# Expert 0's values copied whole by ScalarE, the sigmoid on ScalarE, and a new order beside the expert runs

## The chip, the cores and the metric

The kernel runs on all 8 cores of one Trainium2 chip. Each core computes two of the 16 sequences, with no exchange between cores. The metric is the device time, in microseconds, of the slowest core. Engines are named as in the profile: PE (TensorE; PEld is its weight load), DVE (VectorE), ACT (ScalarE), POOL (GpSimd) and SP (SyncE, which issues the DMAs).

## The reference, cut to what matters

```python
x = x + 0.5 * ffn(layernorm(x))          # L0_ffn
x = x + mixer(layernorm(x))              # recurrence, then softmax attention
x = x + 0.5 * ffn(layernorm(x))
x = x + 0.5 * experts(layernorm(x))      # L1_ffn
x = x + gla(layernorm(x))                # L1_attn
x = x + 0.5 * experts(layernorm(x))

def experts(x):                          # 8 heads, 8 experts, causal
    gates = sigmoid(x @ w_gate); sel = argmax(gates)      # one expert per token and head
    gm = one_hot(sel) * gates
    values = einsum('bhne,ehdk,bnd->bhnk', gm, value_experts, x)
    out = softmax(mask(q @ k.T * SCALE)) @ values
    return einsum('bhne,ehkd,bhnk->bhnd', gm, output_experts, out).sum(heads)

def gla(x):
    g = log_sigmoid(x @ Wg1 @ Wg2 + bg2) / 16
    S[t] = exp(g[t]) * S[t-1] + outer(k[t], v[t]);  o[t] = q[t] @ S[t] * D**-0.5
    o = rms_norm(o) * g_norm_w
    return (o * silu(x @ Wg)) @ Wo
```

## The kernel before

A core holds its two sequences (256 tokens of 128 channels each, as two tiles of 128 tokens) in SBUF. Each engine has one stream of instructions written out ahead of time; the engines meet through semaphores alone.

The experts are evaluated four times, in "runs" 0 to 3: sequences A and B in the first expert layer, then A and B in the second. A run has three parts.

- **Head**: `score_rows` computes the attention scores of a pair of heads, `largest` (DVE, L1293) takes row maxima, ACT takes the exponentials (L1214). In between, `expert_values(j)` computes with three matmuls (L1117 to L1119) what expert `ORDER[j]` gives for one tile, all heads, in one of two PSUM banks, and `select(j)` (DVE, L1281) copies into `values` those heads and tokens whose one-hot mask names the expert. There are 16 steps j: 8 experts by 2 tiles. A bank is free for step j + 2 once step j is copied. Then PE turns the probabilities (L1143) and ACT scales them (L1223).
- **Weigh** (L1156): probabilities by values, on PE, after the last `select`.
- **Output stage**: DVE multiplies the result by coefficients (L1318) that went through DRAM and back by DMA, then for g = 0 to 15 it writes `picked[g % 3]` (L1326) and PE multiplies it by two experts' output matrices (`expert_outputs`, L1170). There are three `picked` buffers, so DVE can be up to three steps ahead. The run ends with `x_done` (L1331).

Other work is put beside these runs as Python generators. A generator yields a point, and `beside.until(point)` in a run's code issues its instructions up to that point: points 1 to 8 are the head's first half (one for each h), 9 to 16 its second, 17 follows weigh, and 18 + g follows output step g. Tables give the points of each stage on each engine: `GLA_AT` for the linear attention of A beside run 1 and of B beside run 2, `END_AT` and `FFN_AT` for the end of B's mixer and its FFN beside run 0 (points have 100 added there), `FRONT_AT` for the `following` run's norm, gates, queries and keys, inside the output stage. Run 3 has nothing beside it.

The linear attention beside runs 1 and 2 goes: statistics and norm (L164, L174 on POOL, L183), turn (L198), `nT` (ACT, L640), its projections (L1376 to L1381, L427), `v_parts` split by ACT (L437) and DVE (L444), four chunks of products and scans on DVE (L465, L476), two products on POOL (`all_prod`, L485), sums on PE (L495), the gate's sigmoid as `1 / (1 + exp(-g))` (exp on ACT, add on POOL at L1473, reciprocal on DVE at L1502), then the norm, the gate and the output projection (L1412, L1417), added to x at L1514.

## Time and profile before

| | us |
|---|---|
| median of 3 runs (lowest, highest) | 295.28 (295.25, 295.62) |
| the profiled execution, its own time | 296.38 |
| its slowest core's span (core 1) | 294.6 |
| its fastest core's span (core 0) | 290.0 |
| busy on core 1: PE, DVE, ACT, POOL | 262.6, 213.0, 124.7, 56.9 |
| one exponential on ACT (L1214), mean; two a head | 0.444 |

The span runs from a core's first to its last instruction. Within core 1, run 0 ends at 142.3 us, run 1 at 198.2, run 2 at 254.5 and run 3 at 292.3. Busy shares are means over stretches with different limits; which engine was waited for must be read in each stretch.

### The profile page before, as it was taken

To read this page: it belongs to the slowest core of one execution; us is meant where nothing else is said; L and a number is where in the kernel's file an instruction comes from. 1 tells how busy PE (TensorE), PEld (TensorE's weight loads), DVE (VectorE), ACT (ScalarE), POOL (GpSimd) and SP (SyncE) were. 2 spreads that over 40 slices of the span, in tenths; PEclk is the share of its full clock that TensorE was granted. 3 is DMA by queue.
4 is the path that set the end of the run, shared out by engine and by line. 5 is a ranking of instruction groups with operands and counts; after the bars stand their busy time and mean duration, and the time that the engine had idled before them with its cause. 6 is when DMAs were issued, how large, how long until landed. Compare 5 with 4: busy or idle time off the path is not lost.

```text
span 294.6 us, 5158 instructions; the slowest of 8 cores (290.0 to 294.6 us)
## 1 busy us (share of the span) xinstructions
PE 262.6 (89%) x1933; PEld 198.7 (67%) x1933; DVE 213.0 (72%) x532; ACT 124.7 (42%) x356; POOL 56.9 (19%) x57
## 2 busy tenths in 40 slices
PE   8878799998799998789999788799987969999896
PEld 6556576447655566789767457796764759867696
DVE  2648978938396547575869987579698966797683
ACT  2154365832578971013378411215971104377000
POOL 5222005991100000120000441200035121000000
PEclk9999999999999999699999999999998999999999
DMA  7994000000009320000191200005702000066200
GB/s 170 321 334 174 0 2 0 3 0 2 0 4 200 88 75 0 2 0 2 22 238 33 72 2 2 0 0 129 164 5 72 0 0 2 23 163 140 57 2 18
DMA packets 7433, 18.57 MB, mean 63 GB/s; under 512 B 944, under 2 KB 4464, under 8 KB 7152
## 3 DMA queue, kind: packets, MB, share of 16 engines
q1 hardware_dynamic: 7408, 18.24, 23.7%
q8 instruction: 15, 0.25, 0.4%
q14 instruction: 10, 0.08, 0.1%
HBM read 17.81 MB, written 0.43 MB: 62 GB/s over the span
## 4 chain that ended last, share of the span: by engine, by line
PE 51%; DVE 27%; issue 7%; POOL 6%; ACT 5%; DMA 3%; POOLq 0%; SPq 0%; DVEq 0%; ACTq 0%
PE bank L1170 14%; DVE all_states L476 5%; PE bank L191 4%; PE bank L1117 4%; PE bank L809 3%; DVE mixer_vaug L1281 3%; PE bank L1119 3%; PE bank L1118 3%; DVE all_turned_place L1326 2%; PE bank L793 2%; DVE all_norm L183 2%; POOL all_rstd L174 2%; PE bank L1102 2%; PE bank L1100 2%; POOL all_prod L485 2%
## 5 line engine op out<-in xcount | busy, mean ns | idle before, releaser
L1281 DVE COPY_PREDICATED mixer_vaug<-moe_onehot,bank 128x512 f32<-128x512 uint32 x64 | 45.1, 728 | 15.9 <-PE bank L1119 15.7
L1170 PE MATMUL bank<-all_pack_moe_o,all_turned_place 128*128 128x128 f32 x352 | 46.8, 283 | 4.3 <-DVE all_turned_place L1326 4.0
L1170 PEld LDWEIGHTS bank<-all_pack_moe_o,all_turned_place 128*128 128x128 f32 x352 | 43.4, 197 | 6.3 <-issue 3.5
L191 PE MATMUL bank<-all_clock_rows 128*128 128x256 bf16 x275 | 38.5, 288 | 1.1 <-POOL all_clock_rows L239 1.1
L1326 DVE TENSOR_TENSOR all_turned_place<-moe_masks,mixer_probs 128x512 f32<-128x512 bf16 x44 | 30.7, 716 | 12.1 <-PE bank L1170 11.9
L1117 PE MATMUL bank<-all_experts_high,moe_n_high 128*128 128x512 f32 x64 | 30.7, 480 | 4.2 <-DVE mixer_vaug L1281 4.1
L191 PEld LDWEIGHTS bank<-all_clock_rows 128*128 128x128 bf16 x275 | 26.8, 103 | 9.6 <-issue 2.9
L1214 ACT ACTIVATE mixer_probs<-mixer_probs,moe_minus_max 128x128 f32<-128x128 f32 x64 | 28.3, 444 | 5.9 <-DVE moe_minus_max L1293 5.8
L476 DVE TENSOR_TENSOR_SCAN all_states<-all_decay,all_states 128x256 f32<-128x256 f32 x32 | 27.5, 899 | 0.0
L1223 ACT ACTIVATE all_turned_place<-bank,moe_top_gate 128x256 f32<-128x256 f32 x64 | 23.2, 418 | 10.0 <-PE bank L1143 9.8
L174 POOL TENSOR_TENSOR all_rstd<-all_var_eps,all_minus_half 128x2 f32<-128x2 f32 x12 | 8.8, 731 | 90.9 <-DVE all_var_eps L169 90.7
L1119 PE MATMUL bank<-all_experts_high,moe_n_low 128*128 128x512 f32 x64 | 25.5, 398 | 0.0
L1118 PE MATMUL bank<-all_low_moe_v,moe_n_high 128*128 128x512 f32 x64 | 25.2, 394 | 0.0
L1170 PE MATMUL bank<-all_pack_moe_o,moe_picked 128*128 128x128 f32 x160 | 22.5, 286 | 1.7 <-DVE moe_picked L1326 1.4
L1170 PEld LDWEIGHTS bank<-all_pack_moe_o,moe_picked 128*128 128x128 f32 x160 | 20.3, 199 | 2.6 <-DVE moe_picked L1326 2.6
L1117 PEld LDWEIGHTS bank<-all_experts_high,moe_n_high 128*128 128x128 f32 x64 | 12.0, 188 | 13.2 <-DVE mixer_vaug L1281 9.9
L485 POOL TENSOR_TENSOR all_prod<-all_states,all_qT 128x1024 f32<-128x1024 f32 x6 | 14.2, 2373 | 30.3 <-DVE all_states L476 30.3
L1293 DVE CUSTOM_DVE_ANT_0 mixer_probs<-bank,all_pack_moe_masks 128x128 f32<-128x128 f32 x64 | 19.0, 355 | 1.0 <-PE bank L1102 0.6
L1326 DVE TENSOR_TENSOR moe_picked<-moe_masks,mixer_probs 128x512 f32<-128x512 bf16 x20 | 15.0, 751 | 2.3 <-PE bank L1170 1.6
L1143 PE MATMUL bank<-all_pack_ffn,mixer_probs 128*128 128x128 f32 x96 | 16.2, 278 | 0.2
L1143 PEld LDWEIGHTS bank<-all_pack_ffn,mixer_probs 128*128 128x128 f32 x96 | 11.4, 140 | 5.7 <-ACT all_turned_place L1223 2.7
L1119 PEld LDWEIGHTS bank<-all_experts_high,moe_n_low 128*128 128x128 f32 x64 | 12.1, 189 | 2.8
(212 smaller groups left out, 440.4 us busy)
## 6 DMA issues: line engine op xcount, KB each, us to landing
moe_masks<-masks_out SPq DMA_DIRECT2D x32, 256.0 KB, 6.2
all_pack_moe_v<-in_moe_v SPq DMA_DIRECT2D x1, 2048.0 KB, 16.7
all_pack_moe_o<-in_moe_o SPq DMA_DIRECT2D x1, 2048.0 KB, 22.4
moe_coefs<-coefs_out SPq DMA_DIRECT2D x8, 256.0 KB, 4.1
all_pack_mix_back<-in_mix_back SPq DMA_DIRECT2D x1, 640.0 KB, 8.9
all_pack_moe_front<-in_moe_front SPq DMA_DIRECT2D x1, 608.0 KB, 11.2
all_pack_mix_front<-in_mix_front SPq DMA_DIRECT2D x1, 581.5 KB, 7.0
all_pack_gla<-in_gla SPq DMA_DIRECT2D x1, 520.5 KB, 22.9
```

What stands on the lines that cost most here:

```text
L191: pe.matmul(k.bank[bank][:, T:2 * T], k.clock_rows[:, 0:P], k.clock_rows[:], start=fresh, stop=True, skip_group_check=True)
L476: dve.tensor_tensor_scan(s.M[:, e, :], s.decay[:, n, :], s.kv[:, e, :], 0.0, ALU.mult, ALU.add).then_inc(s.scan_done, 1)
L485: eng.tensor_tensor(s.prod[:, e, :], s.M[:, e, :], s.qT[:, n, :].unsqueeze(1).broadcast_to([P, D // 2, T]), ALU.mult).then_inc(s.prod_read ...
L1117: pe.matmul(out, high, k.experts_high[:, e, :], start=True, stop=False)
L1118: pe.matmul(out, high, k.experts_low[:, e, :], start=False, stop=False)
L1119: pe.matmul(out, low, k.experts_high[:, e, :], start=False, stop=True).then_inc(s.experts_ready, 1)
L1143: ins = pe.transpose(s_banks[h % 2][:, b * P:(b + 1) * P], s.probs[:, h, b * P:(b + 1) * P], w["ident"])
L1170: ins = pe.matmul(acc[:, t * C:(t + 1) * C], s.picked[g % 3][:, j, t * P:(t + 1) * P], w["moe_o"][:, p, e + j, :], start=(g == 0 and j == ...
L1214: ins = act.activation(s.probs[:, h, at], s.probs[:, h, at], ACT.Exp, scale=-1.0, bias=s.minus_max[:, h, t:t + 1], accum_out=s.sums[:, t * ...
L1223: ins = act.activation(s.probsT[:, h, at], s_banks[h % 2][:, at], ACT.Copy, scale=s.top_gate[:, t * EH + h:t * EH + h + 1])
L1281: dve.copy_predicated(s.values[:, t, :, :], s.onehot[:, t, :, e:e + 1].bitcast(U32).broadcast_to([P, EH, EK]), e_banks[j % 2][:, :].rearra ...
L1326: dve.tensor_tensor(s.picked[g % 3], s.masks[:, p, e:e + 2, :], s.oT[:, p, :].unsqueeze(1).broadcast_to([P, 2, T]), ALU.mult).then_inc(s.p ...
```

## The change

- In runs 1 to 3, ACT copies the two tiles of expert 0's values whole into `values` (a plain copy, not predicated); the later experts' predicated copies overwrite whatever they own. DVE leaves out `select(0)` and `select(1)` there.
- Where there is no bias (the linear attention), the two 128x256 products of a chunk become one of 128x512.
- The sigmoid's add on POOL and reciprocal on DVE become a logarithm and an exponential on ACT: `exp(-ln(1 + exp(-g)))`.
- `kT` and `qT` are copied before `z` is read, with a semaphore of their own.
- All tables get other points, some of them halves; `until(AT_HEAD + 2p - 0.5)` is new in the head, after a pair's scores and maxima. `COEFS_AT` is 1 instead of 2 in runs 1 and 2.

```diff
-GLA_AT = {"tensor": (3, 5, 6, 7, 8, 9, 11, 12, 14, 17, 18, 22, 23), "scalar": (3, 3, 5, 6, 6, 7, 12, 20, 20, 27, 30),
-          "pool": (2, 8, 13, 13, 14, 14, 14), "vector": (0, 1, 6, 8, 10, 12, 13, 16, 20, 22, 24)}
+GLA_AT = {"tensor": (2.5, 4, 4.5, 6.5, 7, 8, 10, 11, 13, 16, 17, 22, 23), "scalar": (2, 3, 4, 4, 4, 5, 17, 17, 20, 20, 27),
+          "pool": (0, 4, 12, 12, 17, 17, 21), "vector": (0, 0.5, 4.5, 7, 8, 10, 12, 20, 22, 25)}
...
-END_AT = {"tensor": (115, 116, 117), "scalar": (116,), "vector": (115, 118)}
...
+END_AT = {"tensor": (114, 115, 116), "scalar": (115,), "vector": (114, 116)}
...
@@ def outer_and_scan
+    if v_bias is None:
+        dve.tensor_tensor(s.kv[:, 2 * chunk:2 * chunk + 2, :], v_bank[:, :].rearrange("p (e t) -> p e t", t=T),
+                          s.kT[:, n, :].unsqueeze(1).broadcast_to([P, 2, T]), ALU.mult).then_inc(s.kv_done, 2)
...
@@ def moe_tensor (the same line stands in moe_vector, after largest)
+        beside.until(AT_HEAD + 2 * p - 0.5)
...
@@ def moe_scalar
+    if r:
+        for j in range(TILES):
+            act.wait_ge(s.experts_ready, of(r, j + 1, SEL))
+            act.activation(s.values[:, j, :, :].rearrange("p h e -> p (h e)"), k.bank[E_BANKS[j % 2]][:, :],
+                           ACT.Copy).then_inc(s.selected, 1)
...
@@ def moe_vector
-            select(h)
+            if r == 0 or h >= TILES:
+                select(h)
...
@@ def gla_scalar
-    act.activation(s.gate[:], x[:, 0:TILES * C], ACT.Copy)
-    act.activation(s.gate_exp[:], x[:, 0:TILES * C], ACT.Exp, scale=-1.0).then_inc(s.gate_exp_ready, 1)
+    chain.link(act.activation(s.gate_exp[:], x[:, 0:TILES * C], ACT.Exp, scale=-1.0))
+    act.activation(s.gate[:], x[:, 0:TILES * C], ACT.Copy).then_inc(s.gate_exp_ready, 1)
+    chain.link(act.activation(s.gate_exp[:], s.gate_exp[:], ACT.Ln, bias=1.0))
+    act.activation(s.gate_exp[:], s.gate_exp[:], ACT.Exp, scale=-1.0).then_inc(s.sigmoid_ready, 1)
```

The first place is DVE in run 1, from the predicated copies of steps 4 and 5 to the first coefficient product. `all_states` are the recurrence's products and states, `moe_coef` the coefficients. Before:

```order
L1281 COPY_PREDICATED mixer_vaug<-moe_onehot,bank 128x512 x2
L1309 RECIPROCAL moe_coef<-moe_sums 128x16
L1310 TENSOR_TENSOR moe_coef<-moe_coef,moe_top_gate 128x16
L465 TENSOR_TENSOR all_states<-bank,all_kT 128x256 x2
L476 SCALAR_TENSOR_TENSOR all_states<-all_decay,all_states 128x256 x2
L1281 COPY_PREDICATED mixer_vaug<-moe_onehot,bank 128x512 x2
L465 TENSOR_TENSOR all_states<-bank,all_kT 128x256 x2
L476 SCALAR_TENSOR_TENSOR all_states<-all_decay,all_states 128x256 x2
L1281 COPY_PREDICATED mixer_vaug<-moe_onehot,bank 128x512
L465 TENSOR_TENSOR all_states<-bank,all_kT 128x256 x2
L476 SCALAR_TENSOR_TENSOR all_states<-all_decay,all_states 128x256 x2
L1281 COPY_PREDICATED mixer_vaug<-moe_onehot,bank 128x512 x3
L1502 RECIPROCAL mixer_qk<-mixer_qk 128x256
L1318 TENSOR_TENSOR mixer_probs<-bank,moe_coefs 128x512
```

And now:

```order
L1289 COPY_PREDICATED mixer_vaug<-moe_onehot,bank 128x512
L1319 RECIPROCAL moe_coef<-moe_sums 128x16
L1320 TENSOR_TENSOR moe_coef<-moe_coef,moe_top_gate 128x16
L1289 COPY_PREDICATED mixer_vaug<-moe_onehot,bank 128x512
L463 TENSOR_TENSOR all_states<-bank,all_kT 128x512
L476 SCALAR_TENSOR_TENSOR all_states<-all_decay,all_states 128x256 x2
L1289 COPY_PREDICATED mixer_vaug<-moe_onehot,bank 128x512 x2
L463 TENSOR_TENSOR all_states<-bank,all_kT 128x512
L476 SCALAR_TENSOR_TENSOR all_states<-all_decay,all_states 128x256 x2
L1289 COPY_PREDICATED mixer_vaug<-moe_onehot,bank 128x512 x4
L1328 TENSOR_TENSOR mixer_probs<-bank,moe_coefs 128x512
```

The last scans now stand ahead of four predicated copies instead of three, and the reciprocal ahead of the first coefficient product is gone.

The second place is PE at the end of run 0's head, where the mixer's end of sequence B (L869, L879, L886) stands beside the run. Before:

```order
L869 MATMUL bank<-all_pack_ffn,mixer_oT 128x128 x8
L1143 MATMUL bank<-all_pack_ffn,mixer_probs 128x128 x3
L1117 MATMUL bank<-all_experts_high,moe_n_high 128x512
L1118 MATMUL bank<-all_low_moe_v,moe_n_high 128x512
L1119 MATMUL bank<-all_experts_high,moe_n_low 128x512
L879 MATMUL bank<-all_pack_ffn,mixer_on 128x128 x2
L1156 MATMUL bank<-all_turned_place,mixer_vaug 64x256 x2
```

And now:

```order
L879 MATMUL bank<-all_pack_ffn,mixer_on 128x128 x2
L1143 MATMUL bank<-all_pack_ffn,mixer_probs 128x128 x3
L1117 MATMUL bank<-all_experts_high,moe_n_high 128x512
L1118 MATMUL bank<-all_low_moe_v,moe_n_high 128x512
L1119 MATMUL bank<-all_experts_high,moe_n_low 128x512
L886 MATMUL bank<-all_pack_mix_back,mixer_onT 128x128 x2
L1156 MATMUL bank<-all_turned_place,mixer_vaug 64x256 x2
```

Each of the three steps stands one step of the head earlier, and L886 is ahead of weigh instead of behind it.

The third place is ACT at the start of run 1: the norm copy for the linear attention is L640, the exponentials are L1214 before and L1220 now. Before:

```order
L1209 ACTIVATE moe_masksT<-bank 64x256
L1214 ACTIVATE mixer_probs,moe_sums<-mixer_probs,moe_minus_max 128x128
L1214 ACTIVATE mixer_probs,moe_sums<-mixer_probs,moe_minus_max 128x256
L1214 ACTIVATE mixer_probs,moe_sums<-mixer_probs,moe_minus_max 128x128
L1214 ACTIVATE mixer_probs,moe_sums<-mixer_probs,moe_minus_max 128x256
L1214 ACTIVATE mixer_probs,moe_sums<-mixer_probs,moe_minus_max 128x128
```

And now:

```order
L1210 ACTIVATE moe_masksT<-bank 64x256
L1214 ACTIVATE mixer_vaug<-bank 128x512 x2
L1220 ACTIVATE mixer_probs,moe_sums<-mixer_probs,moe_minus_max 128x128
L1220 ACTIVATE mixer_probs,moe_sums<-mixer_probs,moe_minus_max 128x256
L1220 ACTIVATE mixer_probs,moe_sums<-mixer_probs,moe_minus_max 128x128
L1220 ACTIVATE mixer_probs,moe_sums<-mixer_probs,moe_minus_max 128x256
L1436 ACTIVATE gla_minus_bg<-all_pack_gla 128x1
L640 ACTIVATE all_nT<-bank 128x256
```

Two whole copies come ahead of the first exponentials, and the norm copy follows the second head's exponentials instead of the third's.

## Rows read from the trace of the kernel before

**Rows 1.** Spans of the cores and their mean granted PE clock.

```profile
core 1: 294.6 us, clock 0.983
core 7: 290.5 us, clock 1.000
```

**Rows 2.** The end of each run (L1331), of core 1, then core 7.

```profile
L1331 DVE SCALAR_TENSOR_TENSOR all_x<-bank,all_x x4: 424/425/425, 141.9 to 291.9; 128x256 f32<-128x256 f32 x4
...
L1331 DVE SCALAR_TENSOR_TENSOR all_x<-bank,all_x x4: 424/424/425, 138.6 to 287.8; 128x256 f32<-128x256 f32 x4
```

**Rows 3.** Core 1, one stretch: busy PE, PEld, DVE, ACT, POOL; granted clock, DMA.

```profile
122.00:127.00 5.00, 5.00 (x27) 5.00 (x27) 1.81 (x3) 0.38 (x1) 0.00 (x0) 0.55 0.00 0
```

**Rows 4.** Timeline of PE, run 0's output stage, core 1: start, length, engine, line.

```profile
117.98 1.16 PE L1170 MATMUL bank<-all_pack_moe_o,all_turned_place 128*128 128x128 f32 x8 [1.22 <-DVE all_turned_place L1326]
120.52 2.07 PE L1170 MATMUL bank<-all_pack_moe_o,moe_picked 128*128 128x128 f32 x8 [1.38 <-DVE moe_picked L1326]
...
126.81 1.06 PE L1170 MATMUL bank<-all_pack_moe_o,moe_picked 128*128 128x128 f32 x8
```

**Rows 5.** The same steps on core 7.

```profile
120.15 1.16 PE L1170 MATMUL bank<-all_pack_moe_o,moe_picked 128*128 128x128 f32 x8 [1.38 <-DVE moe_picked L1326]
...
123.60 1.06 PE L1170 MATMUL bank<-all_pack_moe_o,moe_picked 128*128 128x128 f32 x8
```

**Rows 6.** Timeline of DVE, run 0 from the first coefficient product, core 1.

```profile
114.04 0.69 DVE L1318 TENSOR_TENSOR mixer_probs<-bank,moe_coefs 128x512 f32<-128x512 f32 x1 [1.26 <-PE bank L1156]
...
118.51 0.60 DVE L183 TENSOR_SCALAR all_norm<-all_x,all_mean_var,all_rstd 128x128 f32<-128x128 f32 x2 [0.58 <-POOL all_rstd L174]
```

**Rows 7.** Timeline of DVE, run 1's head and first outputs, core 1.

```profile
151.33 0.72 DVE L1281 COPY_PREDICATED mixer_vaug<-moe_onehot,bank 128x512 f32<-128x512 uint32 x1 [1.03 <-PE bank L1119]
153.65 0.69 DVE L444 TENSOR_TENSOR all_v_parts<-bank,all_v_parts 64x512 fp32r<-64x512 f32 x1 [1.59 <-ACT all_v_parts L437]
...
156.74 0.74 DVE L465 TENSOR_TENSOR all_states<-bank,all_kT 128x256 f32<-128x256 f32 x2
157.39 1.27 DVE L476 TENSOR_TENSOR_SCAN all_states<-all_decay,all_states 128x256 f32<-128x256 f32 x2
158.56 1.34 DVE L1281 COPY_PREDICATED mixer_vaug<-moe_onehot,bank 128x512 f32<-128x512 uint32 x2
...
169.79 0.73 DVE L1281 COPY_PREDICATED mixer_vaug<-moe_onehot,bank 128x512 f32<-128x512 uint32 x1 [0.42 <-PE bank L1119]
171.43 1.75 DVE L1502 RECIPROCAL mixer_qk<-mixer_qk 128x256 f32<-128x256 f32 x1 [0.90 <-POOL mixer_qk L1473]
173.10 0.63 DVE L1318 TENSOR_TENSOR mixer_probs<-bank,moe_coefs 128x512 f32<-128x512 f32 x1
```

**Rows 8.** Timeline of POOL and of ACT in run 1's head, core 1.

```profile
168.20 2.37 POOL L485 TENSOR_TENSOR all_prod<-all_states,all_qT 128x1024 f32<-128x1024 f32 x1 [3.64 <-DVE all_states L476]
...
153.02 0.60 ACT L437 ACTIVATE all_v_parts<-bank 128x512 fp32r<-128x512 f32 x1 [0.22 <-PE bank L427]
```

**Rows 9.** Timeline of PE, run 1 from weigh to run 2's scores, core 1.

```profile
170.58 2.39 PE L1156 MATMUL bank<-all_turned_place,mixer_vaug 128*64 128x128 f32 x28 [0.24 <-DVE mixer_vaug L1281]
172.90 0.64 PE L495 MATMUL bank<-all_prod,all_pack_mix_back 128*32 128x256 f32 x8
174.69 1.13 PE L1170 MATMUL bank<-all_pack_moe_o,all_turned_place 128*128 128x128 f32 x8 [1.15 <-DVE all_turned_place L1326]
...
186.05 0.41 PE L198 MATMUL bank<-all_pack_ffn,all_norm 128*128 128x128 f32 x2 [1.26 <-DVE all_norm L183]
...
197.64 0.49 PE L1100 MATMUL bank<-moe_kT,moe_qT 64*128 64x128 f32 x4
```

**Rows 10.** Timeline of DVE in run 3, core 1: its longest wait.

```profile
275.67 0.69 DVE L1318 TENSOR_TENSOR mixer_probs<-bank,moe_coefs 128x512 f32<-128x512 f32 x1 [2.03 <-DMA moe_coefs<-coefs_out]
```

**Rows 11.** Timeline of PE in run 3's head, core 1: one step of its second half.

```profile
266.80 0.48 PE L1117 MATMUL bank<-all_experts_high,moe_n_high 128*128 128x512 f32 x1
...
267.83 0.48 PE L1117 MATMUL bank<-all_experts_high,moe_n_high 128*128 128x512 f32 x1
```

More of the change, by code:

```diff
@@ L1278, in select @@
         dve.wait_ge(s.experts_ready, of(r, j + 1, SEL))
-        if j >= TILES:
+        if r and j < 2 * TILES:
+            dve.wait_ge(s.selected, of(r, TILES, SEL))
+        elif j >= TILES:
             dve.wait_ge(s.selected, of(r, j - TILES + 1, SEL))
@@ L1301, in moe_vector @@
         largest(2 * p + 1)
+        beside.until(AT_HEAD + 2 * p - 0.5)
         for h in (2 * p, 2 * p + 1):
-            select(h)
+            if r == 0 or h >= TILES:
+                select(h)
             beside.until(AT_HEAD + h)
@@ L1432, in gla_scalar @@
     yield at[2]
+    act.wait_ge(s.qk_psum, n + 1)
+    act.activation(s.kT[:, n, :], v[:, T:2 * T], ACT.Copy)
+    act.activation(s.qT[:, n, :], v[:, 0:T], ACT.Copy).then_inc(s.qkT_ready, 1)
+    yield at[3]
     act.wait_ge(s.qkz_ready, n + 1)
```

38 lines of the change are left out of this document (14 added, 24 removed).

## The prediction

> **What bounds the kernel now.** I read the spans of the cores first. Core 7 ran at full granted clock throughout and took 290.5 us; core 1, the slowest, had 0.983 on average and took 294.6 [rows 1]. The ends of the runs say where the difference arose: run 0 ended at 141.9 on core 1 and at 138.6 on core 7, a gap of 3.3 us out of the final 4.1 [rows 2]. On core 1 the granted clock is 0.55 between 122 and 127, a stretch almost wholly at the 1.2 GHz level [rows 3]. The PE timeline there shows two waits for DVE, 1.22 and 1.38 us, and then an output step (eight records) of 2.07 us [rows 4] where core 7, after the same 1.38 us wait, takes 1.16 [rows 5]. From step 2 to step 5 core 1 takes 126.81 - 120.52 = 6.29 us and core 7 takes 123.60 - 120.15 = 3.45, so the low clock cost core 1 2.84 us. The waits themselves cost every core.
>
> In run 1's head the DVE timeline is nearly without gaps: waits of 1.03 us for values, 1.59 for ACT's `v_parts`, 0.42, then 0.90 for POOL ahead of the reciprocal [rows 7]. So DVE's own queue sets the head, and POOL and PE hang behind its last scans. The output stage that follows is PE's: 24.5 us from 173.10 to 197.64, in which PE waits 1.15 us for the first `picked` and 1.26 us for the next norm [rows 9]. Run 2 repeats run 1. Run 3, with nothing beside it, is PE's in its head: a step of its second half takes 267.83 - 266.80 = 1.03 us, with no wait printed on PE [rows 11]; then DVE waits 2.03 us for the coefficients' DMA [rows 10].
>
> **The change part by part.**
>
> *Run 0, the mixer's end earlier.* Before, the first coefficient product starts at 114.04, after a wait for weigh, and the norm is applied at 118.51 after a wait for POOL, with only two `picked` written ahead of it; PE starves meanwhile [rows 6, 4]. Now L886 stands ahead of weigh, so DVE adds x and does the statistics (about 1.4 us) while weigh runs, in the 1.26 us that it waited. L886 moved ahead of weigh (0.5 us of PE) lets the first product start only at about 114.35, 0.3 later. After it: product 0.66, step 0 written 0.61, norm 0.6 (POOL's power runs beside the first two), step 1, second product, step 2. Step 0's matmuls start at 115.75 and take 0.9, step 1 at 116.95, step 2 at 118.3. Before, step 2 started at 120.52 on core 1 and 120.15 on core 7. After step 2 the turn and FFN matmuls come (about 0.5), then steps 3 and 4, ending at 121.5; step 5 started at 126.81. That is 5.3 us on core 1, 2.84 of it clock, so 2.5 on a core at full clock. The next run's norm now comes behind one more output step too; for that I take 0.7, about half of the 1.26 us that PE waits for the same norm in run 1 [rows 9]. Run 0: 3.2 us at full clock, 6.0 on core 1. Bounds: 0.7 (only the wait for the norm shrinks, if L886 waits for ACT and delays weigh as much as it gains) to 3.8 (both waits of 1.22 and 1.38 and the 1.26 in front).
>
> *Whole copies on ACT in runs 1 to 3.* Two predicated copies take 1.34 us [rows 7], some 0.61 each in a dense queue, so 1.22 us leave DVE in each run. ACT has no such copy into `values` before; the nearest row is `v_parts`, 128x512 from PSUM, 0.60 [rows 8], so 1.2 us ahead of the first exponentials. They are done while ACT waits for the first maxima or push the first exponentials back, but the norm copy now stands behind two heads' exponentials instead of three (a head's two take 0.89, by the mean in the table), so `nT` comes about 0.9 earlier.
>
> *What it does to the chain in runs 1 and 2.* I walk it with the rows' durations. `nT` is 0.9 earlier, and its projections follow it without the expert step of about 0.7 us of PE that stood between (1.03 less the turning [rows 11]): L444 can start 1.6 earlier, at 152.05. DVE has little left to do until then and waits about 3.3 us, 0.7 more than the 1.03 + 1.59 = 2.62 of now: the cover that the predicated copies gave is gone. From L444 to the last scan DVE has what it had plus two predicated copies less one (the table puts four, not three, behind the last scans): 0.61 more. Last scan: 168.20 - 1.60 + 0.61 = 167.2. POOL's product 2.37 [rows 8], the sums now ahead of weigh 0.6, weigh's first half 1.4 (half of 2.8; 28 of its 32 records take 2.39 [rows 9]): the first coefficient product starts at 171.6. Before it was 173.10 [rows 7], because the reciprocal (1.75 after a 0.90 wait for POOL) stood ahead of it. So 1.5 us. Bounds: 0 (L444 no earlier, and the sums delay weigh) to 2.7 (the waits of 1.03 and 1.59 filled as well). I take 1.5, nearer to the walk.
>
> *The sigmoid.* 1.75 us leave DVE and POOL's add goes; ACT gets a logarithm and an exponential, 0.4 each by its neighbours, at a point where ACT waits for the sums. Its gain is within the 1.5.
>
> *One product of 512 for two of 256.* Two take 157.39 - 156.74 = 0.65 us; a 128x512 product from PSUM takes 0.63 [rows 7], and the scan must now wait for the whole of it. I cost it at 0; bounds -0.1 to +0.1 for each of eight. The Trainium skill (VectorE: DVE Perf Modes, the section on the TRN2 errata) gives a PSUM-source operation 120 cycles plus one per element at 0.96 GHz and says that a large tile pays the fixed part once. By that estimate each merging saves 0.125 us, 1.0 us over both runs; the rows show that two neighbours without a wait overlap, and I keep 0.
>
> *The output stage of runs 1 and 2.* L1514 now comes behind `picked` 7 instead of 6, and the next norm behind output step 8. PE has one more step (0.89 us) to do in the 1.26 us wait [rows 9], and one step less afterwards. I take 1.5 us for the stage: the 1.26, and 0.24 for DVE being one `picked` further ahead when it waits for x. Bounds 0 to 1.8. Together 3.0 us a run, 6.0 for both.
>
> *Run 3.* DVE saves 1.22 us where PE is the bound, and the DMA of the coefficients still ends last. ACT's copies use its own waits. 0.1 us; bounds -0.6 (ACT delays the last exponentials, so the coefficients) to +0.6.
>
> *Sum.* At full clock 3.2 + 6.0 + 0.1 = 9.3 us: core 7 would take 290.5 - 9.3 = 281.2. The slowest core stood 4.1 above it; 2.84 of this is run 0's low clock, which should go with its waits. I leave the remaining 1.3 and add 0.9 for a new drop elsewhere, since PE is thinner in the head: 283.4. The profiled execution's own time was 1.8 above its span (296.38 against 294.6), giving 285.2, and the median of the runs shown is 1.1 below that execution: 284.1. I say 284.0.
>
> **The rivals.**
>
> *B, the head gives nothing.* ACT's copies and the long ACT block (`kT`, `qT`, `z`, split, logarithm, without exponentials in between) arrive at the same time as before, and DVE waits for what it no longer has to do. For it: DVE already waits 1.59 us there for ACT. Against it: the norm copy is a head earlier, and the reciprocal goes in any case. Then runs 1 and 2 gain 1.5 each instead of 3.0: 287.0.
>
> *C, the clock.* Run 0's drop stays or reappears in runs 1 and 2. For it: drops hit only some cores and places. Against: the longest waits go. It adds 2.84 for one drop: 286.8, with two 289.7.
>
> *D, slower.* Between the first chunk and weigh, 13.5 us, DVE paces PE: two chunks now stand one predicated copy apart, each pausing PE by about 1 us. PE has about 9.2 us of work at full clock there. If that stretch ran at the 1.2 GHz level, it would take 18.4, and weigh 2.8 more: 4.9 + 2.8 = 7.7 us a run, 15.4 for both, 299.4. It decides from about 11 us of such loss, so only if both runs drop for nearly their whole stretch. Waits of up to 1.3 us did not bring core 7's clock down. The Trainium skill (TensorE: Matmul & The Clock Gate, the section on PSUM-queue cycling) describes such a loss: short idle times between groups of matmuls make the clock alternate between its levels. By that rule D would cost most where PE is fed bank by bank, as here; core 7's rows with a clock of 1.000 under the same feeding speak against it.
>
> *E, no change.* The gains are real but the slowest core is set by waits I have not seen, as a stalled semaphore order between PE's new half points and ACT. It would need 9 us of them: about 294.5.
>
> **How the numbers follow.** Forecast 0.60, B 0.20, C 0.12, D 0.04, E 0.04. The range runs from 280.0 (upper bounds in part: run 0 3.8, runs 1 and 2 4.5 each, less the drop I added) to 289.0 (B with a drop, or C with nearly two), leaving out D and E and a little at each end. This kernel's measurements tell about 0.2% (0.6 us) from no change. Faster: all of A, B, C and half of E, 0.94; same 0.02; slower 0.04.
>
> **What would show it.** In the changed profile: in run 0 the second output step follows the first without a wait over 0.5 us and the granted clock there is 1.00 on every core; in run 1, L444 starts about 10 us after the statistics (before 11.3) and the first coefficient product about 29.3 us after them (before 30.8); no PE wait over 0.5 us at the turn of the next norm; run 3 as long as before within 0.6. The forecast is wrong if DVE's waits in run 1's head sum to 4.5 us or more, if weigh waits for POOL's second product by over 1 us, or if a core shows a mean clock below 0.97.

## The result: faster by 1.1%, outside the range

The changed kernel takes 292.87 us (median of 4 runs, 292.36 to 293.89); the kernel before takes 295.45 in the same comparison. The ratio of the compared executions is 0.9887, with an interval from 0.9852 to 0.9921 (the two medians alone give 0.9913, inside it). The prediction was 284.0 us with a range from 280 to 289, so the sign was right and the size was not: 2.6 us came of the 11.3 that were expected. The profiled execution took 292.71 us. In the later experiments many executions, or single pairs of cores in them, show a low clock over more than half of the span and are left out, so some comparisons rest on one or two executions and have no interval; there I go by the lengths of the runs inside one execution, which repeat within 0.1 us at full clock where the coefficients come in time.

The spans first. In the changed kernel the slowest core is core 3:

```profile
core 1: 288.9 us, clock 0.982
...
core 3: 290.9 us, clock 0.965
```

All cores now lie between 288.9 and 290.9, with mean clocks from 0.965 to 0.982. Before, core 7 had a clock of 1.000 and 290.5 us [rows 1]. So the fastest core won 1.1 us (290.0 to 288.9) and the slowest 3.7. Where they were won and lost follows from the starts of `x_done` (L1331 before, L1341 now), which end each run. Before, core 1 is the slowest [rows 2]; of core 3 now:

```profile
L1341 DVE SCALAR_TENSOR_TENSOR all_x<-bank,all_x x4: 425/425/425, 136.8 to 288.2; 128x256 f32<-128x256 f32 x4
```

From the timelines of DVE I took all four starts on every core:

| us | before, all cores | now, all cores | forecast |
|---|---|---|---|
| end of run 0 | 138.1 to 138.9 at full clock (four cores), 141.1 to 141.9 (four) | 135.2 to 136.8 | -3.2 at full clock, low clock gone |
| length of run 1 | 55.85 to 55.90 (two cores 57.0) | 56.4 to 57.3 | -3.0 |
| length of run 2 | 56.32 to 56.35 | 57.1 to 57.5 | -3.0 |
| length of run 3 | 37.0 (five cores; others up to 37.8) | 37.0 | -0.1 |

On the slowest cores this is -5.0, +1.1, +1.0 and -0.8, together the 3.7 us. Run 0 did about what was forecast. Runs 1 and 2 were to give 6.0 us and cost 2.1 instead. The question is what they lost.

**Run 0.** DVE on core 3, then PE: start, length, engine and line, with the wait in brackets.

```profile
115.16 0.69 DVE L1328 TENSOR_TENSOR mixer_probs<-bank,moe_coefs 128x512 f32<-128x512 f32 x1
...
116.49 0.60 DVE L183 TENSOR_SCALAR all_norm<-all_x,all_mean_var,all_rstd 128x128 f32<-128x128 f32 x2
...
116.72 2.18 PE L1170 MATMUL bank<-all_pack_moe_o,all_turned_place 128*128 128x128 f32 x16 [0.38 <-DVE all_turned_place L1336]
118.74 0.38 PE L198 MATMUL bank<-all_pack_ffn,all_norm 128*128 128x128 f32 x2
```

The norm follows the first `picked` without a wait for POOL, and the two PE waits of 1.22 and 1.38 us [rows 4] have become one of 0.38. The granted clock is 1.00 here on all eight cores. The median end of run 0 of the four full-clock cores moved from 138.5 to 135.9 (median of all cores), 2.7 us.

**Run 1's head.** DVE on core 3, from the values' second part to the first coefficient product:

```profile
147.20 0.69 DVE L444 TENSOR_TENSOR all_v_parts<-bank,all_v_parts 64x512 fp32r<-64x512 f32 x1 [1.12 <-ACT all_v_parts L437]
...
150.91 0.67 DVE L463 TENSOR_TENSOR all_states<-bank,all_kT 128x512 f32<-128x512 f32 x1
151.69 1.27 DVE L476 TENSOR_TENSOR_SCAN all_states<-all_decay,all_states 128x256 f32<-128x256 f32 x2
...
156.24 1.67 DVE L1320 TENSOR_TENSOR moe_coef<-moe_coef,moe_top_gate 128x16 f32<-128x16 f32 x1
...
162.91 0.75 DVE L1289 COPY_PREDICATED mixer_vaug<-moe_onehot,bank 128x512 f32<-128x512 uint32 x1 [1.45 <-PE bank L1119]
...
170.32 0.69 DVE L1328 TENSOR_TENSOR mixer_probs<-bank,moe_coefs 128x512 f32<-128x512 f32 x1 [1.36 <-PE bank L1156]
```

The first part went as forecast: `x_done` to L444 is 147.20 - 136.83 = 10.37 us, where core 1 before needed 153.65 - 141.85 = 11.80 [rows 7; `x_done` in the timeline]; in run 2 it is 10.12 for 11.79. What follows did not. From L444 to the first coefficient product it was 173.10 - 153.65 = 19.45 us [rows 7] and is now 170.32 - 147.20 = 23.12 (22.5 to 23.4 over the cores); the forecast had 19.55. In run 2 it was 19.90 and is 23.5 to 23.8. One line is out of all proportion: L1320 multiplies 128x16 elements and takes 1.67 us. POOL and PE at that time:

```profile
155.53 2.34 POOL L485 TENSOR_TENSOR all_prod<-all_states,all_qT 128x1024 f32<-128x1024 f32 x1 [6.80 <-DVE all_states L476]
...
157.96 0.38 PE L1133 MATMUL bank<-all_pack_ffn,moe_coef 128*16 128x128 f32 x1 [3.38 <-DVE moe_coef L1320]
158.56 0.84 PE L1143 MATMUL bank<-all_pack_ffn,mixer_probs 128*128 128x128 f32 x3
```

```profile
157.00:162.00 5.00, 4.04 (x17) 3.75 (x18) 4.12 (x6) 1.00 (x3) 0.87 (x1) 0.50 0.01 3
```

L1320 ends at 157.91, when POOL's product ends (157.87). PE's turn of the coefficients (L1133) waited 3.38 us for it (3.37 or 3.38 on every core), and in that wait or right behind it PE falls to the 1.2 GHz level: the granted clock from 157 to 162 is 0.50 on core 3, as the line above shows behind the five engines' busy times, and 0.57 to 0.74 on the others; three transposes take 0.84 instead of 0.49. Then DVE waits for PE (1.45 us). From 154 to 163 the clock is 0.62 on cores 3 to 5, whose run 1 takes 57.0 to 57.3 us, and 0.81 on the other five, whose run 1 takes 56.4 to 56.7. In run 2 the wait is 3.43 or 3.44 us and the clock from 212 to 220 is 0.57 to 0.65 on every core. The edit behind this is `COEFS_AT`, 2 before and 1 now in runs 1 and 2: it puts the multiplication one predicated copy earlier on DVE and PE's turn one step earlier. The prediction names it nowhere.

**Output stage.** It went from 24.65 us (first coefficient product to `x_done`, 197.75 - 173.10) to 193.83 - 170.32 = 23.51: 1.14 us, where 1.5 was forecast. PE's wait for the norm is gone, and one of 0.74 for the gated values has come:

```profile
177.83 0.44 PE L1422 MATMUL bank<-all_pack_ffn,mixer_oT 128*128 128x128 f32 x2 [0.74 <-POOL mixer_oT L1495]
...
181.72 1.16 PE L1170 MATMUL bank<-all_pack_moe_o,moe_picked 128*128 128x128 f32 x8 [0.33 <-DVE moe_picked L1336]
```

### The profile page after: what moved, and what is told of

The parts are those of the page before. It is cut to its first block, busy times and chain, and to the rows that moved or that the text cites. A ratio compares the mean times of both kernels' runs of the same rounds, so it can differ in the third digit from the quotient of the medians.

```text
span 290.9 us, 5156 instructions; the slowest of 8 cores (288.9 to 290.9 us)
## 1 busy us (share of the span) xinstructions
PE 261.9 (90%) x1933; PEld 201.4 (69%) x1933; DVE 208.1 (72%) x516; ACT 128.7 (44%) x366; POOL 56.4 (19%) x55
## 4 chain that ended last, share of the span: by engine, by line
PE 59%; DVE 24%; ACT 7%; issue 7%; POOL 3%; POOLq 0%; DVEq 0%; ACTq 0%
PE bank L1170 15%; PE bank L191 5%; PE bank L1117 4%; DVE all_states L476 4%; PE bank L1119 3%; PE bank L1118 3%; PE bank L809 3%; PE bank L1143 3%; DVE mixer_vaug L1289 3%; PE bank L793 2%; ACT mixer_probs L1220 2%; DVE all_turned_place L1336 2%; PE bank L973 2%; PE bank L1156 2%; PE bank L616 2%
## 5 line engine op out<-in xcount | busy, mean ns | idle before, releaser
L1289 DVE COPY_PREDICATED mixer_vaug<-moe_onehot,bank 128x512 f32<-128x512 uint32 x58 | 41.4, 731 | 18.4 <-PE bank L1119 18.2
L1170 PE MATMUL bank<-all_pack_moe_o,all_turned_place 128*128 128x128 f32 x352 | 44.7, 278 | 1.4 <-DVE all_turned_place L1336 0.8
L1170 PEld LDWEIGHTS bank<-all_pack_moe_o,all_turned_place 128*128 128x128 f32 x352 | 41.5, 192 | 3.4 <-DVE all_turned_place L1336 1.7
L1336 DVE TENSOR_TENSOR all_turned_place<-moe_masks,mixer_probs 128x512 f32<-128x512 bf16 x44 | 31.5, 739 | 8.7 <-PE bank L1170 8.3
L1220 ACT ACTIVATE mixer_probs<-mixer_probs,moe_minus_max 128x128 f32<-128x128 f32 x64 | 28.2, 444 | 1.6 <-DVE moe_minus_max L1301 1.6
L476 DVE TENSOR_TENSOR_SCAN all_states<-all_decay,all_states 128x256 f32<-128x256 f32 x32 | 26.1, 856 | 0.5
L1170 PE MATMUL bank<-all_pack_moe_o,moe_picked 128*128 128x128 f32 x160 | 21.7, 278 | 0.7 <-DVE moe_picked L1336 0.7
L1170 PEld LDWEIGHTS bank<-all_pack_moe_o,moe_picked 128*128 128x128 f32 x160 | 19.5, 192 | 1.2 <-DVE moe_picked L1336 1.2
L1143 PE MATMUL bank<-all_pack_ffn,mixer_probs 128*128 128x128 f32 x96 | 17.5, 295 | 0.0
L1143 PEld LDWEIGHTS bank<-all_pack_ffn,mixer_probs 128*128 128x128 f32 x96 | 12.7, 151 | 5.2 <-ACT all_turned_place L1229 2.1
L1336 DVE TENSOR_TENSOR moe_picked<-moe_masks,mixer_probs 128x512 f32<-128x512 bf16 x20 | 13.8, 689 | 2.5 <-PE bank L1170 2.3
```

Source lines behind the costliest of these rows:

```text
L476: dve.tensor_tensor_scan(s.M[:, e, :], s.decay[:, n, :], s.kv[:, e, :], 0.0, ALU.mult, ALU.add).then_inc(s.scan_done, 1)
L1143: ins = pe.transpose(s_banks[h % 2][:, b * P:(b + 1) * P], s.probs[:, h, b * P:(b + 1) * P], w["ident"])
L1170: ins = pe.matmul(acc[:, t * C:(t + 1) * C], s.picked[g % 3][:, j, t * P:(t + 1) * P], w["moe_o"][:, p, e + j, :], start=(g == 0 and j == ...
L1220: ins = act.activation(s.probs[:, h, at], s.probs[:, h, at], ACT.Exp, scale=-1.0, bias=s.minus_max[:, h, t:t + 1], accum_out=s.sums[:, t * ...
L1289: dve.copy_predicated(s.values[:, t, :, :], s.onehot[:, t, :, e:e + 1].bitcast(U32).broadcast_to([P, EH, EK]), e_banks[j % 2][:, :].rearra ...
L1336: dve.tensor_tensor(s.picked[g % 3], s.masks[:, p, e:e + 2, :], s.oT[:, p, :].unsqueeze(1).broadcast_to([P, 2, T]), ALU.mult).then_inc(s.p ...
```

## The experiments

The theory, T, is that the earlier coefficients cost runs 1 and 2 more than everything else in the change gives them: DVE's multiplication stands still beside POOL's product, PE waits in line behind it, and the low clock follows. The rivals look for the loss in the rest of the new order. In all that follows a stretch is the difference between two starts in one execution's DVE timeline, and "the changed kernel" is the starting point unless another is named.

### e1_coefs2: the coefficients back at point 2

```diff
-COEFS_AT = (2, 1, 1, 1)
+COEFS_AT = (2, 2, 2, 1)
```

> The changed kernel with COEFS_AT back to 2 in runs 1 and 2 (coefficients one expert step later). Theory T (the 3.38 us in which PE waits for the coefficients, and the low clock behind it, took the gain of runs 1 and 2): DVE multiplies the coefficients about when POOL's product ends, PE has one more expert step to do, so PE's wait falls to 1.5 us or less, runs 1 and 2 shorten by 1.5 to 3 us each, and the time falls to 287 to 290. Rival U (the head lost its gain to ScalarE's copies and its long block, and the coefficients' wait only shows what DVE would have waited for anyway): no change, 292.9 within 0.6.

288.65 us against 296.83 to 298.16 of the kernel before on that chip: ratio 0.9701 (0.9649 to 0.9753). Run 1 is 54.42 on the four cores without a low clock in it and 54.53 on core 2, where one costs little; run 2 is 54.31 and 54.35 on the two without and 54.50 on core 2. So each run lost 2.0 to 3.1 us by that one number. The other cores still have a low clock in run 1 or 2 and take 55.1 to 55.3. Core 4, DVE, then PE:

```profile
156.78 1.08 DVE L1320 TENSOR_TENSOR moe_coef<-moe_coef,moe_top_gate 128x16 f32<-128x16 f32 x1
...
157.92 0.28 PE L1133 MATMUL bank<-all_pack_ffn,moe_coef 128*16 128x128 f32 x1 [0.88 <-DVE moe_coef L1320]
```

The multiplication still stands still (1.08 us), but later in POOL's product, and PE waits 0.88 instead of 3.38. T holds, and its rival, which expected no change, does not.

### e3_before_coefs1: the same number in the old order

The kernel before, with `COEFS_AT = (2, 1, 1, 1)`.

> The kernel before with COEFS_AT 1 in runs 1 and 2, nothing else. There the coefficients' multiplication stands ahead of the second chunk, so POOL's product has not begun and PE waits little: T expects 295.3 within 0.8, and the multiplication at 0.18 us. If placing the transposition one step earlier is costly by itself, 1 to 3 us slower.

Run 1 takes 55.86 to 55.90 us (two cores 57.0) and run 2 56.32, both as before; the lowest time is 296.71 (the kernel before on that chip: 296.83 to 298.16). Here the multiplication takes 0.17 us, because POOL's first product starts 2.5 us after its end, and PE waits 1.16 us, with a granted clock of 1.00 from 154 to 164 (core 1). So the number does no harm by itself. In the new order the first chunk is one step earlier and the second two (points 7 and 8, where they were 8 and 10), and the multiplication comes behind both and so beside POOL. Core 1 of e3:

```profile
156.38 0.17 DVE L1310 TENSOR_TENSOR moe_coef<-moe_coef,moe_top_gate 128x16 f32<-128x16 f32 x1
...
156.61 0.28 PE L1133 MATMUL bank<-all_pack_ffn,moe_coef 128*16 128x128 f32 x1 [1.16 <-DVE moe_coef L1310]
...
159.08 2.39 POOL L485 TENSOR_TENSOR all_prod<-all_states,all_qT 128x1024 f32<-128x1024 f32 x1 [5.55 <-DVE all_states L476]
```

### e4_keep_clock: how much of it is the clock

```diff
@@ moe_tensor, ahead of turn_coefs
+            if r in (1, 2):
+                keep_clock(pe, k, 2, 24, fresh=True)
```

> The changed kernel with 24 dummy matmuls (0.11 us each, 2.7 us) ahead of PE's wait for the coefficients in runs 1 and 2; their results are not used. The wait stays, only the idle time is filled. T expects the granted clock of the stretch behind it to be 1.00 and a gain of what the low clock costs, 0.5 to 2 us per run: 289.5 to 292. If the low clock there is covered by DVE's queue, no change, 292.9.

Twenty-four idle matmuls take 2.80 us of the wait. On cores 2 to 7 the multiplication is as long as in the changed kernel (1.67 us), PE's wait is 0.74, and the granted clock is 1.00 throughout runs 1 and 2; core 4:

```profile
154.65 1.67 DVE L1322 TENSOR_TENSOR moe_coef<-moe_coef,moe_top_gate 128x16 f32<-128x16 f32 x1
...
152.83 2.80 PE L191 MATMUL bank<-all_clock_rows 128*128 128x256 bf16 x24
156.37 0.28 PE L1133 MATMUL bank<-all_pack_ffn,moe_coef 128*16 128x128 f32 x1 [0.74 <-DVE moe_coef L1322]
...
157.00:162.00 5.00, 5.00 (x35) 3.71 (x34) 4.93 (x9) 2.62 (x8) 0.00 (x0) 1.00 0.39 100
```

Run 1 takes 55.1 and run 2 54.95. So of what the earlier coefficients cost, the stall itself is 55.1 - 54.4 = 0.7 us in run 1 (0.6 in run 2), and the low clock is the rest: 1.3 to 2.2 us in run 1 and 2.1 to 2.5 in run 2. The one execution that can be compared took 288.43 us, below the 289.5 to 292 expected, which had allowed the low clock 0.5 to 2 us a run. That is as fast as e1: the stall is still there, but cores 2 to 7 have no low clock in runs 1 and 2, where in e1 seven of eight cores have one in at least one of them.

### e2_pool_after_coef and e5_coef_free: who stands still

```diff
@@ e2: gla_pool, ahead of the first product
+    pool.wait_ge(k.moe.coef_ready, n + 2)
@@ e5: e1_coefs2, with the same wait, and in moe_vector
-        if h == COEFS_AT[r] - 1:
+        if h == (0 if r in (1, 2) else COEFS_AT[r] - 1):
```

> The changed kernel, in which POOL's first product of each linear attention also waits for the coefficients' multiplication on DVE. If a DVE operation with two SBUF inputs stands still while POOL's product runs, that multiplication takes 0.18 instead of 1.67 us and PE's wait of 3.38 us falls to about 1.9; T then expects runs 1 and 2 to be 1 to 2 us shorter each, 289 to 291. If the 1.67 us have another cause, the multiplication stays at 1.67. U: no change in time.

> The changed kernel in which, in runs 1 and 2, DVE multiplies the coefficients behind its copy of step 8 as there, POOL's first product waits for that, and PE transposes them one step later. T: the multiplication takes 0.18 us and PE does not wait for it (under 0.3 us), so DVE's 0.9 us of standing still that are left with COEFS_AT 2 go too; runs 1 and 2 take 53.4 to 54.2 us instead of 54.42 in that run, the time is 287.3 to 288.3. U: no change against COEFS_AT 2.

In e2 POOL starts only when the coefficients are multiplied. The multiplication is back at 0.17 us (core 4):

```profile
156.06 0.17 DVE L1320 TENSOR_TENSOR moe_coef<-moe_coef,moe_top_gate 128x16 f32<-128x16 f32 x1
...
156.29 0.28 PE L1133 MATMUL bank<-all_pack_ffn,moe_coef 128*16 128x128 f32 x1 [1.88 <-DVE moe_coef L1320]
...
156.32 2.39 POOL L485 TENSOR_TENSOR all_prod<-all_states,all_qT 128x1024 f32<-128x1024 f32 x1 [7.75 <-DVE moe_coef L1320]
```

Run 1 is 54.6 us on five cores and run 2 54.4 on five, the kernel 288.8 (ratio 0.9708, 0.9615 to 0.9802): nearly the same as e1, without touching `COEFS_AT`. In e5 neither PE nor the multiplication waits, and yet nothing more is gained: run 1 is 54.57 and run 2 54.37, where 53.4 to 54.2 was expected and e1 has 54.42 and 54.31; the two executions took 288.50 and 288.98 (287.3 to 288.3 expected). The stall has moved to DVE's next operation with two inputs in SBUF, the scans of the third chunk (core 0; two take 1.27 us when undisturbed):

```profile
156.07 2.32 DVE L476 TENSOR_TENSOR_SCAN all_states<-all_decay,all_states 128x256 f32<-128x256 f32 x2
...
154.90 2.36 POOL L485 TENSOR_TENSOR all_prod<-all_states,all_qT 128x1024 f32<-128x1024 f32 x1 [7.77 <-DVE moe_coef L1320]
```

The kernel before had half of this: its scans took 1.80 beside POOL's product. Where the multiplication is held, it ends within 0.04 us of POOL's product: 157.91 against 157.87 in the changed kernel, 157.86 against 157.84 in e1. Predicated copies and products from PSUM, which stood beside POOL in the same traces, kept their 0.6 to 0.7 us. The Trainium skill (SBUF — State Buffer, the sections "SBUF: two separate sides" and "Who interferes with whom") states just this: VectorE and GpSimd have one pair of SBUF ports in common, a VectorE instruction with two SBUF inputs contends for it with a GpSimd one that reads SBUF, and whoever starts second stands still until the other has ended. The traces agree: an operation of 0.17 us took 1.67 and ended with POOL's product.

### e6_unmerged: two products of 256 again

This is e5_coef_free with the two 128x256 products of the kernel before.

> As coef_free, but with two products of 256 per chunk as before the change. Theory M: merging costs 0.13 us per chunk (the first scan starts 0.78 us behind the product's start instead of 0.65), so without it runs 1 and 2 are shorter by up to 0.5 us each if DVE paces them, and 0 if PE or POOL does. The Trainium skill's section on the TRN2 errata (VectorE: DVE Perf Modes) would have it longer, by 0.125 us a chunk, 0.5 us a run.

Run 1 takes 54.30 to 54.33 us (one core with a low clock 55.6) and run 2 54.07 to 54.10; e5 had 54.57 and 54.37. The kernel took 288.0. Merging costs 0.27 us a run. In the timeline of e6 (core 0), the scans of every chunk start 0.65 or 0.66 us after the products:

```profile
149.12 0.75 DVE L465 TENSOR_TENSOR all_states<-bank,all_kT 128x256 f32<-128x256 f32 x2
149.77 1.27 DVE L476 TENSOR_TENSOR_SCAN all_states<-all_decay,all_states 128x256 f32<-128x256 f32 x2
```

With the merged product this is 151.69 - 150.91 = 0.78 in the first chunk of the changed kernel, and 0.71 in the other three of run 1. That adds 0.13 + 3 x 0.05 = 0.28 us in run 1, just what the run lost. Two products take 0.75 us in all, and the first scan starts before the second has ended; the merged one takes 0.67, and the scan starts behind its end.

### e9_end_tables: the tables of run 0 and of the norms alone

The kernel before with the new `END_AT`, `FFN_AT` and `FRONT_AT` and nothing else.

> The kernel before with the changed points of END_AT, FFN_AT and FRONT_AT alone. The forecast's terms for these: run 0 ends 2.5 us earlier on a core at full clock (138.6 to about 136.1), no low clock in run 0, runs 1 and 2 shorter by up to 1.3 us each from the norm behind one more output step, run 3 at 37.0. In all 4 to 5 us at full clock and up to 2.8 more on a core that had the low clock: 288.5 to 291.5 where the kernel before has 295.3. If the gain of run 0 needs the rest of the change: no more than 1 us.

289.62 us in one execution (the kernel before: 297.24 in one on that chip). Run 0 ends at 135.0 to 136.8 with one wait of 0.38 on PE and no low clock; runs 1 and 2 take 55.36 and 55.82 on all eight cores, each 0.5 less than before, all of it in the output stage (24.14 for 24.65); up to 1.3 was expected of it. Three lines of tables bring the kernel before as far as the whole change does, and further; what the rest of the change would add, its `COEFS_AT` takes away again.

### e7_no_whole: without ScalarE's whole copies

e1_coefs2, with `select(0)` and `select(1)` back on DVE and no copies on ACT.

> The changed kernel with COEFS_AT 2 in runs 1 and 2 and without ScalarE's whole copies: DVE copies expert 0's values by mask as before. Theory W: DVE waits 3.5 us in that head, so its two extra copies cost nothing there, while ACT's exponentials and the norm copy come up to 1.2 us earlier; runs 1 and 2 are 0 to 1 us shorter than 54.42, run 3 stays at 37.0: 286.8 to 288.7. The forecast's theory (DVE's queue paces the head, two copies are 1.22 us a run): 1.0 to 1.3 us longer in each of runs 1 and 2, 290.6 to 291.3.

At full clock run 1 takes 54.35 (e1: 54.42) and run 2 54.50 (e1: 54.31 and 54.35). Run 3 takes 37.0 on four cores and 37.7 to 38.3 on the other four, where DVE waits 1.96 to 2.59 us for the coefficients' DMA; two of these are the slowest cores, and the kernel took 289.89 where 286.8 to 288.7 was expected. So the whole copies give nothing in run 1 and 0.15 to 0.2 us in run 2. In run 3 nothing is gained on the cores whose coefficients come in time; whether the late ones have to do with the copies is open, since e10 and e13, which keep the copies, have them too. Core 3, DVE: e7, whose wait here is 1.27 us, and then e1, where it is 2.13.

```profile
143.68 0.29 DVE L1294 CUSTOM_DVE_ANT_0 mixer_probs<-bank,all_pack_moe_masks 128x128 f32<-128x128 f32 x1 [1.27 <-PE bank L1102]
146.00 0.69 DVE L444 TENSOR_TENSOR all_v_parts<-bank,all_v_parts 64x512 fp32r<-64x512 f32 x1 [1.12 <-ACT all_v_parts L437]
```

```profile
143.92 0.29 DVE L1301 CUSTOM_DVE_ANT_0 mixer_probs<-bank,all_pack_moe_masks 128x128 f32<-128x128 f32 x1 [2.13 <-PE bank L1102]
146.24 0.69 DVE L444 TENSOR_TENSOR all_v_parts<-bank,all_v_parts 64x512 fp32r<-64x512 f32 x1 [1.12 <-ACT all_v_parts L437]
```

Seen from `x_done` (135.71 and 135.87), L444 starts at 10.29 and at 10.37. What DVE no longer has to do ahead of L444 turns into waiting for PE's scores.

### e10_best, e11_coefs3, e12_reciprocal, e13_short_fill

e10 is e1_coefs2 with unmerged products; the others are e10 with one edit each. All four ran on one chip, where the kernel before took 296.9.

```diff
@@ e11
-COEFS_AT = (2, 2, 2, 1)
+COEFS_AT = (2, 3, 3, 1)
@@ e12: the sigmoid as before, at points 12 (ACT) and 16 (DVE)
+    pool.tensor_scalar(s.gate_exp[:], s.gate_exp[:], 1.0, None, ALU.add).then_inc(s.one_added, 1)
+    dve.reciprocal(s.gate_exp[:], s.gate_exp[:]).then_inc(s.sigmoid_ready, 1)
@@ e13: moe_tensor, after turn_probs(h)
+        if r in (1, 2) and h in (1, 2):
+            keep_clock(pe, k, 2, 7, fresh=True)
```

> The changed kernel with the coefficients one step later in runs 1 and 2 (COEFS_AT 2, as in e1_coefs2) and with two products of 256 for one of 512 (as in e6_unmerged), without e6's wait on POOL. If merging costs 0.26 us a run by itself, run 1 takes 54.42 - 0.26 = 54.15 at full clock and run 2 54.1, and the kernel 288.1. If the gain of e6 over e5 depended on POOL's wait, the runs stay at 54.4 and the kernel at 288.6. In either case the coefficient multiplication takes about 1.1 us beside POOL's product, or less where DVE reaches it later.

288.48 us median, lowest 287.67, ratio 0.9704 (0.9676 to 0.9732). At full clock run 1 is 54.1 (four cores) and run 2 53.90 and 53.95 (two cores); with a low clock in them run 1 takes 54.25 to 55.0 and run 2 54.1 to 54.8. The 54.15 and 54.1 hold: merging costs by itself, POOL's wait had no part in it.

> e10 with the coefficients another step later (COEFS_AT 3 in runs 1 and 2). While POOL's first product runs, DVE then has two predicated copies and the products of the third chunk, none of which stood still beside POOL so far. If only operations with two inputs in SBUF stand still, the multiplication takes 0.18 us, the third chunk's scans at most 0.3 more than 1.27, and each run gets 0.5 to 0.9 us shorter than in e10, provided that the coefficients still come in time: their transfer took about 7 us and had some 2.4 us to spare, of which one step takes 1.7. If DVE's whole queue merely shifts the stall to whatever stands there, the scans take it (2.3 us for two, as in e5_coef_free) and the runs stay as long as in e10.

287.83 us median, lowest 287.35, ratio 0.9702 (0.9673 to 0.9732): not to be told from e10. Core 6, DVE, and then core 0:

```profile
155.72 1.80 DVE L476 TENSOR_TENSOR_SCAN all_states<-all_decay,all_states 128x256 f32<-128x256 f32 x2
...
158.31 0.17 DVE L1320 TENSOR_TENSOR moe_coef<-moe_coef,moe_top_gate 128x16 f32<-128x16 f32 x1
```

```profile
166.77 0.69 DVE L1328 TENSOR_TENSOR mixer_probs<-bank,moe_coefs 128x512 f32<-128x512 f32 x1 [2.32 <-DMA moe_coefs<-coefs_out]
```

The multiplication is free, but the scans are held for 0.53 us (0.3 was the most that I expected), so 0.53 of stall stands where e10 has 0.90. The shortest runs are 53.77 (run 1) and 53.60 (run 2), 0.3 below e10's, not 0.5 to 0.9. And the coefficients no longer come in time: the first coefficient product waits for their DMA on six cores in run 1 (1.66 to 2.96 us, where weigh alone makes it wait 1.36) and on seven in run 2 (1.69 to 3.06). Core 1 takes 55.13 and 55.28 us for the two runs with no low clock in either. Point 3 is too late for the transfer, and what it gains in the stall it loses there.

> e10 with the sigmoid as before: the add on POOL behind its second product, the reciprocal on DVE ahead of the first coefficient product. The prediction holds that moving it to ACT was part of what each run gains. If the reciprocal (1.75 us) delays the first coefficient product by what it overhangs weigh's end (add 0.7 behind POOL's second product at 166.05, reciprocal to about 168.6 against 168.37), each run gets 0.3 to 1.0 us longer than in e10. If DVE's wait for weigh (1.36 us) covers it, the runs are equal within 0.1.

289.5 us, ratio 0.9758 (0.9723 to 0.9793). At full clock run 1 takes 54.35 and run 2 54.56: 0.25 and 0.6 us more than e10. POOL's add went into the gap behind its product, the reciprocal of 1.74 us starts right behind the last predicated copy and ends at about the time at which weigh does, so on core 0 the first coefficient product comes 30.80 us after `x_done` (166.09 - 135.29), 0.2 later than on core 3 of e10 (167.47 - 136.87). That is just under the 0.3 to 1.0 expected in run 1, and the middle of it in run 2.

> e10 with seven idle matmuls of 128x256 (0.11 us each) ahead of two expert steps in the second half of the heads of runs 1 and 2, where PE waits 0.9 to 1.0 us for a free bank. If such waits are what lets the clock fall on some cores (windows at 0.75 to 0.82, 0.7 us of a run), those cores' run 1 goes from 55.1 to 54.2, and the slowest core gains up to 1 us. If the fill only delays the expert steps, all cores lose up to 0.3 us a run.

The fill works where it stands: run 1 takes 54.09 to 54.13 us and run 2 53.91 to 53.96, on all eight cores, and none has a low clock in them, which costs some cores up to 0.9 us a run in e1, e7 and e10. It costs nothing. Yet the kernel takes 288.86 us (ratio 0.9740, 0.9713 to 0.9767), no less than e10, for run 3 is long on most cores: 37.02 on core 6 and 37.7 to 40.6 on the other seven. Core 5, DVE and PE, run 3:

```profile
266.52 0.69 DVE L1330 TENSOR_TENSOR mixer_probs<-bank,moe_coefs 128x512 f32<-128x512 f32 x1 [3.31 <-DMA moe_coefs<-coefs_out]
...
268.09 3.23 PE L1170 MATMUL bank<-all_pack_moe_o,all_turned_place 128*128 128x128 f32 x16 [2.43 <-DVE all_turned_place L1338]
```

The coefficients' DMA comes 2 us late on core 5 and 0.7 to 1.7 on the other six; PE waits 2.43 us where core 6 waits 0.38, and on core 5 its sixteen matmuls then take 3.23 us instead of 2.02. On the other late cores there is no low clock, only the wait. In e10 five cores wait for this DMA, in e7 four, before four, core 1 among them [rows 10], in the changed kernel two, and those by no more than weigh takes anyway. Why it is late was not tried: the cores may get in each other's way with these transfers, but not only when they run in step, since in e10 they begin run 3 up to 2.9 us apart.

## Why the prediction was wrong, step by step

| term, us | forecast | measured | by |
|---|---|---|---|
| run 0 at full clock | -3.2 | -2.7 | ends of run 0 |
| run 0's low clock | gone | gone | clock 1.00 there on all cores |
| `x_done` to L444, each run | -1.6 | -1.43 (run 1), -1.67 (run 2) | rows 7 and the timeline of after |
| L444 to the first coefficient product | +0.1 | +3.1 to +4.0 (run 1), +3.6 to +3.9 (run 2) | the same, all cores |
| the same with the coefficients at 2 | | +1.1 (run 1), +0.8 (run 2) | e1, full clock |
| the same, unmerged too | | +0.8 (run 1), +0.4 (run 2) | e10, full clock |
| reciprocal and add off DVE and POOL | within the 1.5 | 0.25 (run 1), 0.6 (run 2) | e12 |
| output stage, each run | -1.5 | -1.14, of which 0.51 by `FRONT_AT` | after, e9 |
| merging | 0 (-0.1 to +0.1 for each chunk) | +0.05 to +0.15 for each, +0.27 a run | e6 |
| run 3 | -0.1 | 0 (37.0, now on every core) | ends of run 3 |

The step that failed is the sentence "From L444 to the last scan DVE has what it had plus two predicated copies less one: 0.61 more." It puts this part at +0.1 us a run, and it was +3.1 to +4.0: more than everything that the rest of the change gave in runs 1 and 2. It adds up durations as each engine showed them in the old order, and so misses three things.

First, `COEFS_AT` stands in the list of changes but has no term in the sum. It moves one operation of 0.18 us on DVE and one turn on PE, which looked like nothing. With the coefficients at 2 the kernel comes to 288.65 us, at 1 to 292.87 (on another chip), and the runs differ by 2.0 to 3.1 us each at full clock against now. The prediction's own rule, to name what is queued behind a waiting instruction, was not applied to PE's turn of the coefficients.

Second, a duration is not a property of the operation. The row to see was there: beside POOL's product, two scans took 1.80 us in the kernel before where they took 1.27 elsewhere. The new order puts POOL's product beside a different operation each time: DVE is held 0.53 us in the kernel before, 1.49 now, 0.90 with the coefficients at 2. Of the 1.1 us that remain in run 1 of e1, 0.37 is this and 0.28 the merged product; 0.1 the forecast had itself. The rest, 0.35, lies behind POOL's second product. Core 3 of e1, POOL, PE, DVE:

```profile
162.05 2.39 POOL L485 TENSOR_TENSOR all_prod<-all_states,all_qT 128x1024 f32<-128x1024 f32 x1 [5.12 <-DVE all_states L476]
...
165.14 2.82 PE L1156 MATMUL bank<-all_turned_place,mixer_vaug 128*64 128x256 f32 x32
...
166.78 0.69 DVE L1328 TENSOR_TENSOR mixer_probs<-bank,moe_coefs 128x512 f32<-128x512 f32 x1 [1.37 <-PE bank L1156]
```

From the start of POOL's product to the first coefficient product it is 166.78 - 162.05 = 4.73 us, where the forecast had 2.37 + 0.6 + 1.4 = 4.4. The largest part is weigh's first half, put at 1.4: DVE starts 166.78 - 165.14 = 1.64 us after weigh does.

Third, the low clock. Rival D had the mechanism (PE fed in pieces between the first chunk and weigh) and a condition: it decides only if nearly the whole stretch runs at 1.2 GHz. What came was one wait of 3.38 us, longer than any that D looked at, and a granted clock of 0.62 or 0.81 over the nine microseconds around it in run 1 and of 0.57 to 0.65 over eight in run 2, which cost 1.3 to 2.5 us a run. D was too dear in its whole and too unlikely in its part; a smaller version, one drop in each of the two runs on every core, was the case to price. Rival C had that size (289.7 for two drops), but on top of 3.0 us gained in each run. The signs were on the list: a core's mean clock below 0.97 (0.965 on core 3), waits of DVE in run 1's head of 4.5 us or more (6.0 on core 3, without the last one for weigh), and a first product later than 29.3 us after the statistics (33.0 on core 3). Two small slips changed nothing: core 7 has a wait of 1.38 us in rows 5, not only waits of up to 1.3, and E's 294.5 would take 10.5 us of waits on top of 284.0, not 9.

The whole copies were taken to free 1.22 us of DVE in each run. That they free it is right; that it shortens the runs by as much is not, as e7 shows (nothing in run 1, 0.15 to 0.2 us in run 2). The forecast had itself noted that DVE's waits ahead of L444 would grow (3.3 us, measured 3.5 in run 1 and 3.3 in run 2), and should have drawn the conclusion that most of the 1.22 is in those waits.

On the merged product the prediction kept 0 against an estimate of a gain of 0.125 us for each by the Trainium skill (VectorE: DVE Perf Modes, the section on the TRN2 errata). The measurement is a loss of 0.05 to 0.15 for each chunk, since the two products without a wait between them overlap and the first scan does not wait for the second (e6). By the Trainium skill's formula the two small ones would be dearer; here the measurement decides.

The best version is e11_coefs3, with e10_best equal to it within the measurement: 0.9702 of the kernel before (0.9673 to 0.9732), where the changed kernel is at 0.9887 (0.9852 to 0.9921). It is the change less its merged product, with the coefficients at point 3 instead of 1 in runs 1 and 2. The forecast's 284.0 is not reached by it: even on core 6, where the coefficients come in time, run 1 has 0.35 us more between L444 and the first coefficient product than was forecast (165.78 - 145.88 = 19.90), all of it behind POOL's second product; the output stage gives 0.4 less; and on the slowest core, core 1, runs 1 and 2 are 1.4 and 1.7 us longer than the shortest, because its coefficients come late.
